# Parts of q and k read back once per part, and the transposed scores' exponentials masked by GpSimd instead of mask matmuls

## The diff under test

The DRAM scratch of q is laid out by half, part, channel of a head, head and token, so that one partition of the stack reads one long row. Each part has its own semaphore; the parts 0 and 1 are stored first, then part 0 is read back, part 2 stored when it is there, and parts 1 and 2 read. One DMA fills all the rows of the q stack that hold the same part (nine reads of each half instead of twelve). The mask matmul of `probs` is left out; GpSimd sets the exponentials outside the window to zero in place with one affine select for each block, and `pv` waits for those. All places in the order of the steps are new numbers.

```diff
-    "qkd": ([-5.536, 5.834], 0),
-    "qks": ([-2.869, 7.483], 0),
+    "qkd": ([-4.579, 1.373], 0),
+    "qks": ([-0.314, 7.059], 0),
...
-    "probs": ([7.149, 10.74, 15.002, 18.826], 0.836),
-    "pv": ([10.019, 13.65, 18.264, 22.696], 0),
+    "probs": ([6.913, 11.01, 15.065, 18.877], 0.712),
+    "pv": ([9.926, 14.112, 18.399, 22.105], 0),
...
+    ("probs", "pool"): 0.435,
...
 
-        q_dram = nc.dram_tensor("q_parts_dram", (3, D, NT * P), BF16).ap()
+        q_dram = nc.dram_tensor("q_parts_dram", (BATCH // HALF, 3, DH, HEADS, HCOLS), BF16).ap()
         k_dram = nc.dram_tensor("k_parts_dram", (3, GROUPS * DH, NT * P), BF16).ap()
         c_dram = nc.dram_tensor("c_dram", (STATE, NT * P), F32).ap()
         m_dram = nc.dram_tensor("max_dram", (3 * HEADS, NT * P), BF16).ap()
@@ -324,12 +325,13 @@
         alog_ok = sem("a_log_clamped")
         stats_ok, rstd_ok, xln_ok, xb_ok = (sem(n) for n in ("stats_ready", "rstd_ready", "xln_ready", "xb_ready"))
         q1_ok, q2_ok, q3_ok = (sem(n) for n in ("part1_ready", "part2_ready", "part3_ready"))
-        scr_w, st_ok = sem("parts_in_dram"), sem("stack_ready")
+        scr_w = [sem(f"part{i + 1}_in_dram") for i in range(3)]
+        st_ok = sem("stack_ready")
         m_ok, mdram, mrow_ok = sem("max_split"), sem("max_in_dram"), sem("max_rows_ready")
         da_rdy, dbu_ok, scan_ok, cm_ok, ns_ok = (sem(n) for n in ("dA_ready", "dBu_ready", "state_ready", "cs_ready", "summed"))
         z_stats, z_rstd, z_nmr, z_ok = (sem(n) for n in ("z_stats", "z_rstd", "z_nmr", "z_ready"))
         y_read, cw_ok, skip_ok = sem("y_read"), sem("conv_weights_ready"), sem("skip_weights")
-        x_dbl = sem("x_projected")
+        x_dbl, probs_ok = sem("x_projected"), sem("probs_masked")
         x2_ok, x2_late = sem("x_gated"), sem("x_gated_last")
         c_dr = sem("c_in_dram")
         c_ld = [sem(f"c_loaded{i}") for i in range(C_SLOTS)]
@@ -389,22 +391,36 @@
                              .to_broadcast([P, 1, UNITS, SEQ]))\
                   .then_inc(c_ld[n % C_SLOTS], 16)
 
+            def store_part(hf, i):
+
+                for m in range(2):
+                    sp.dma_start(q_dram[hf, i, :, 8 * m:8 * m + 8, :].rearrange("d h t -> h d t"), q_parts[i][:, m, :]).then_inc(scr_w[i], 16)
+                sp.dma_start(k_dram[i, :, hf * BANK:(hf + 1) * BANK], k_parts[i]).then_inc(scr_w[i], 16)
+
+            def load_part(hf, i):
+
+                rows = [s for s in range(len(Q_PARTS)) if Q_PARTS[s] == i]
+                sp.wait_ge(scr_w[i], 16 * 3 * (hf + 1))
+                sp.dma_start(q_st[hf][DH * rows[0]:DH * (rows[-1] + 1), :, :].rearrange("p h t -> p (h t)"),
+                             q_dram[hf, i].rearrange("(s d) h t -> s d (h t)", s=1).to_broadcast([len(rows), DH, HEADS * HCOLS])).then_inc(st_ok, 16)
+                for s in range(len(K_PARTS)):
+                    if K_PARTS[s] == i:
+                        sp.dma_start(k_st[DH * s:DH * (s + 1), :, hf * BANK:(hf + 1) * BANK],
+                                     k_dram[i, :, hf * BANK:(hf + 1) * BANK].rearrange("(g d) t -> d g t", d=DH)).then_inc(st_ok, 16)
+
             for step in order_of("sp"):
                 kind, *a = step
                 if kind == "qkd":
 
-                    hc = slice(a[0] * BANK, (a[0] + 1) * BANK)
-                    for i, ready in enumerate((q1_ok, q2_ok, q3_ok)):
+                    for i, ready in enumerate((q1_ok, q2_ok)):
                         sp.wait_ge(ready, 3 * (a[0] + 1))
-                        sp.dma_start(q_dram[i, :, hc].rearrange("(m p) t -> p m t", m=2), q_parts[i][:, :, :]).then_inc(scr_w, 16)
-                        sp.dma_start(k_dram[i, :, hc], k_parts[i]).then_inc(scr_w, 16)
+                        store_part(a[0], i)
                 if kind == "qks":
-                    hc = slice(a[0] * BANK, (a[0] + 1) * BANK)
-                    sp.wait_ge(scr_w, 16 * 6 * (a[0] + 1))
-                    for s in range(len(Q_PARTS)):
-                        rows = slice(DH * s, DH * (s + 1))
-                        sp.dma_start(q_st[a[0]][rows, :, :], q_dram[Q_PARTS[s], :, hc].rearrange("(h d) t -> d h t", d=DH)).then_inc(st_ok, 16)
-                        sp.dma_start(k_st[rows, :, hc], k_dram[K_PARTS[s], :, hc].rearrange("(g d) t -> d g t", d=DH)).then_inc(st_ok, 16)
+                    load_part(a[0], 0)
+                    sp.wait_ge(q3_ok, 3 * (a[0] + 1))
+                    store_part(a[0], 2)
+                    load_part(a[0], 1)
+                    load_part(a[0], 2)
                 if kind == "maxT":
                     b = a[0]
                     bc = slice(b * SEQ, (b + 1) * SEQ)
@@ -473,7 +489,7 @@
                     g.tensor_tensor(rstd[:, ts], nmr[:, ts], half_neg[:, ts], ALU.pow).then_inc(rstd_ok, 1)
                 if kind == "qk2":
                     if a[0] == 1:
-                        pool.wait_ge(scr_w, 16 * 6)
+                        pool.wait_ge(scr_w[2], 16 * 3)
                     for i in range(3):
 
                         n = 3 * a[0] + i
@@ -500,6 +516,16 @@
                         i = KD * n + k
                         pool.wait_ge(scan_ok, i + 1)
                         g.tensor_tensor(s_t[:, i % STATE_SLOTS, :], s_t[:, i % STATE_SLOTS, :], c_sb[:, n % C_SLOTS, :], ALU.mult).then_inc(cm_ok, 1)
+                if kind == "probs":
+
+                    b, gr = a
+                    for i, (kt, qt) in enumerate(BLOCKS):
+                        pool.wait_ge(*emptied(("p", b, gr, i)))
+                        pr = pt[:, 3 * gr + i, :].rearrange("p (j q) -> p j q", j=QG)
+                        if kt == qt:
+                            g.affine_select(pr, pr, [[0, QG], [1, P]], ALU.is_ge, zero, 0, -1).then_inc(probs_ok, 1)
+                        else:
+                            g.affine_select(pr, pr, [[0, QG], [-1, P]], ALU.is_gt, zero, 0, 1).then_inc(probs_ok, 1)
                 if kind == "xb":
 
                     b = a[0]
@@ -604,7 +630,7 @@
 
                         b = bank(("q", hf, i) if i < 2 else ("k", hf))
                         if hf == 1 and i == 0:
-                            act.wait_ge(scr_w, 16 * 6)
+                            act.wait_ge(scr_w[0], 16 * 3)
                         if i < 2:
                             s.activation(q_parts[0][:, i, :], b[:, :], ACT.Copy).then_inc(q1_ok, 1)
                         else:
@@ -615,6 +641,8 @@
                                  b[:, 0:256].rearrange("p (tg d) -> p tg d", d=DH), ACT.Copy).then_inc(freed["act"], 1)
                 if kind == "qk2":
                     hf = a[0]
+                    if hf == 1:
+                        act.wait_ge(scr_w[1], 16 * 3)
                     for i in range(3):
                         act.wait_ge(*emptied(("q", hf, i) if i < 2 else ("k", hf)))
                         if i < 2:
@@ -684,7 +712,8 @@
                     if b >= 1 and g == 0:
                         act.wait_ge(filled, fill_no[("pv", b - 1, 1)] + 1)
                     if b == 0 and g == 2:
-                        act.wait_ge(scr_w, 16 * 12)
+                        for stored_part in scr_w:
+                            act.wait_ge(stored_part, 16 * 6)
                     for i in range(len(BLOCKS)):
                         s.activation(pt[:, 3 * g + i, :], bank(("p", b, g, i))[:, :], ACT.Exp, scale=0.25).then_inc(freed["act"], 1)
                 if kind == "pv":
@@ -1123,7 +1152,7 @@
                     b, c = a
                     if c == 0:
                         pe.wait_ge(ld_g, 80)
-                        pe.wait_ge(st_ok, 16 * 12 * (b // 2 + 1))
+                        pe.wait_ge(st_ok, 16 * 9 * (b // 2 + 1))
                     for i in range(3):
                         q, h, nh = MAX_BANKS[3 * c + i]
                         bk = bank(("s", b, 3 * c + i))
@@ -1150,14 +1179,12 @@
                         pe.wait_ge(kones, 16)
                     for i, (kt, qt) in enumerate(BLOCKS):
                         bk = bank(("p", b, g, i))
-                        m = msk[:, 3:4, :] if kt == qt else msk[:, 0:1, :]
                         k0, q0 = b * SEQ + kt * P, b % HALF * SEQ + qt * P
-                        mm(bk[:, :].rearrange("p (j q) -> p j q", j=QG), id_b, m.to_broadcast([P, QG, P]), True, False)
                         mm(bk[:, :].rearrange("p (j q) -> p j q", j=QG), k_st[0:STACK + 3, g, k0:k0 + P],
-                           q_st[b // HALF][0:STACK + 3, g * QG:(g + 1) * QG, q0:q0 + P], False, True).then_inc(filled, 1)
+                           q_st[b // HALF][0:STACK + 3, g * QG:(g + 1) * QG, q0:q0 + P]).then_inc(filled, 1)
                 if kind == "pv":
                     b = a[0]
-                    pe.wait_ge(*emptied(("p", b, 3, 2)))
+                    pe.wait_ge(probs_ok, len(BLOCKS) * GROUPS * (b + 1))
                     for q in range(TPB):
                         bk = bank(("pv", b, q))
                         ks = [i for i, (kt, qt) in enumerate(BLOCKS) if qt == q]
```

(71 more changed lines are left out.)

## The computation

```python
scores = jnp.einsum('btgqd,bsgd->bgqts', Q, K) / jnp.sqrt(jnp.float32(D))
allowed = (j <= i) & (i - j < SWA_SIZE)
scores = jnp.where(allowed[None, None, None], scores, NEG_INF)
p = jax.nn.softmax(scores, axis=-1)
att = jnp.einsum('bgqts,bsgd->btgqd', p, V).reshape(B, T, M)
...
def step(state, inp):
    d, b, c, u = inp
    dA = jnp.exp(d[..., None] * A)
    state = state * dA + (d * u)[..., None] * b[:, None, :]
    y = jnp.einsum('bdn,bn->bd', state, c)
    return (state, y)
...
x = x + attn(layernorm(x)); x = x + xattn(ctx, layernorm(x)); x = x + ffn(layernorm(x))
```

## The kernel as it stood

| | |
|---|---|
| time, median of 3 runs | 298.34 us (295.71 to 299.68) |
| profiled execution: its time, its span | 298.04 us, 296.1 us |
| PE busy | 253.2 us, 86% |
| DVE busy | 215.9 us, 73% |
| ACT busy | 201.1 us, 68% |
| POOL busy | 167.7 us, 57% |
| mask matmuls, PE, x96 | 37.2 us, mean 387 ns |
| share of the chain of waits: PE, ACT, DVE | 61%, 17%, 10% |

### Its profile

How to read it: one execution, slowest core, us unless ns; L and a number is a source line. 1 busy time by engine, 2 the same in 40 slices (tenths; PEclk the granted TensorE clock), 3 DMA queues, 4 the chain that set the end, 5 groups by cost and what they waited for, 6 DMA issues and landing times.

```text
span 296.1 us, 4476 instructions
## 1 busy us (share of the span) xinstructions
PE 253.2 (86%) x1486; PEld 182.3 (62%) x1490; DVE 215.9 (73%) x397; ACT 201.1 (68%) x366; POOL 167.7 (57%) x185
## 2 busy tenths in 40 slices
PE   7589787499999999898999998898899959875645
PEld 7465675286677775576587765476748847574223
DVE  0235559258669883998899779789848897897980
ACT  2057799045485798579807996899589578936861
POOL 2020839307784982495819821969399668981420
PEclk9699999699999999999999999999999999979975
DMA  6906799706016999230301011101130203000001
GB/s 231 326 3 130 255 123 107 108 2 215 0 35 216 130 119 165 57 127 1 92 25 57 16 51 28 57 15 35 55 79 13 72 1 101 8 0 18 20 0 37
DMA packets 20425, 23.16 MB, mean 78 GB/s; under 512 B 1895, under 2 KB 19375, under 8 KB 20015
## 3 DMA queue, kind: packets, MB, share of 16 engines
q1 hardware_dynamic: 19388, 21.05, 32.5%
q10 hardware_dynamic: 1014, 1.83, 1.7%
HBM read 19.69 MB, written 3.18 MB: 77 GB/s over the span
## 4 chain that ended last, share of the span: by engine, by line
PE 61%; ACT 17%; DVE 10%; issue 8%; DMA 2%; SPq 0%; DVEq 0%; ACTq 0%
PE ring L1004 35%; PE d_bu L1004 15%; PE y_acc L1042 6%; ACT q_part L754 3%; ACT d_a L591 3%; ACT pt L689 3%; DVE s_t L902 2%; DMA pt<-in_convw 2%; PE ring L1237 2%; ACT q_half L748 1%; DVE ff_hmax L981 1%; ACT L591 1%; ACT L666 1%; DVE q_half L970 1%; DVE q_half L975 1%
## 5 line engine op out<-in xcount | busy, mean ns | idle before, releaser
L502 POOL TENSOR_TENSOR s_t<-s_t,c_sb 128x512 f32<-128x512 f32 x64 | 80.8, 1285 | 32.4 <-DVE s_t L902 32.3
L902 DVE TENSOR_TENSOR_SCAN s_t<-d_a,d_bu 128x512 f32<-128x512 f32 x64 | 74.3, 1204 | 7.5 <-ACT d_a L591 4.4
L1004 PE MATMUL d_bu<-diag,dtuT 128*128 128x256 f32 x256 | 61.7, 382 | 3.5 <-DVE s_t L902 2.9
L591 ACT ACTIVATE d_a<-dt_sb,a_neg 128x255 f32<-128x255 f32 x128 | 54.2, 505 | 0.1
L1004 PEld LDWEIGHTS d_bu<-diag,dtuT 128*128 128x128 f32 x256 | 46.5, 190 | 11.8 <-DVE s_t L902 4.0
L1004 PE MATMUL ring<-msk 128*128 128x512 bf16 x96 | 37.2, 387 | 8.2 <-issue 6.7
L866 DVE TENSOR_REDUCE m_neg<-ring 128x2 f32<-128x512 f32 (+1 forms) x48 | 30.1, 681 | 13.1 <-PE ring L1004 13.1
L1042 PE MATMUL y_acc<-id_f,s_t 128*128 128x128 f32 x256 | 34.9, 282 | 0.0
L1042 PEld LDWEIGHTS y_acc<-id_f,s_t 128*128 128x128 f32 x256 | 30.9, 147 | 4.1 <-issue 1.2
L689 ACT ACTIVATE pt<-ring 128x512 f32<-128x512 f32 x48 | 25.1, 602 | 7.8 <-PE ring L1004 7.7
L492 POOL TENSOR_SCALAR_AFFINE_SELECT diag<-bT 128x512 f32<-128x512 f32 x32 | 20.6, 647 | 3.2 <-ACT bT L636 3.2
(11 more groups left out here) (158 smaller groups left out, 456.1 us busy)
## 6 DMA issues: line engine op xcount, KB each, us to landing
c_sb<-c_dram SPq DMA_DIRECT2D x32, 256.0 KB, 3.9
q_half<-q_parts_dram SPq DMA_DIRECT2D x12, 256.0 KB, 10.1
q_parts_dram<-q_part SPq DMA_DIRECT2D x6, 256.0 KB, 3.9
x_sb<-in_x SPq DMA_DIRECT2D x2, 512.0 KB, 11.5
wtmp<-in_w1T SPq DMA_DIRECT2D x1, 1024.0 KB, 5.4
wtmp<-in_w2T SPq DMA_DIRECT2D x1, 1024.0 KB, 4.8
wtmp<-in_w3T SPq DMA_DIRECT2D x1, 1024.0 KB, 7.1
out_dram<-x SPq DMA_DIRECT2D x8, 128.0 KB, 1.7
```

The lines of the kernel that those rows point to most:

```text
L502: g.tensor_tensor(s_t[:, i % STATE_SLOTS, :], s_t[:, i % STATE_SLOTS, :], c_sb[:, n % C_SLOTS, :], ALU.mult).then_inc(cm_ok, 1)
L591: s.activation(d_a[:, i % 4, j * SEQ + 1:(j + 1) * SEQ], dt_sb[:, k, b * SEQ + 1:(b + 1) * SEQ], ACT.Exp, scale=a_neg[:, k * STATE + row + ...
L902: v.tensor_tensor_scan(s_t[:, i % STATE_SLOTS, :], d_a[:, i % 4, :], d_bu[:, i % DBU_SLOTS, :], 0.0, ALU.mult, ALU.add).then_inc(scan_ok, 1)
L1004: return nc.tensor.matmul(o, w, m, start=first, stop=last)
```

## Timing with the edit

The kernel now needs 11.3% more time.

The changed kernel takes 331.28 us (median of 4 runs, 330.31 to 332.70) against 298.03 us before: a ratio of 1.113, 95% interval 1.104 to 1.121. It is 33 us slower. The profiled execution has a span of 328.4 us.

What follows compares the result with a forecast made beforehand. It took the wait for the stack reads and TensorE, fullest engine in the transposed scores, as limits, GpSimd becoming one too. 298.3 less 5 (reads), 5 (masks) and about 1 (engines that follow) gave 287 us, between 277 and 299.

Steps and rivals of the forecast that it cites:

- The reads save 5 of the 6.48 us in which TensorE waits for the stack: Before the first score matmuls: reading each q/k part once written, in nine long-row transfers, saves 5 of TensorE's 6.48 us idling.
- The mask matmuls are worth 10.5 us of TensorE, of which half come through: Transposed scores, roughly 100 to 200 us: removing 48 mask matmuls at 0.218 us frees 10.5 us of TensorE; 5 us gained.
- GpSimd goes to 94 of the 100 us between 100 and 200 and PV waits for it: Transposed scores: 48 selects at 0.67 us add 32 us, GpSimd rises from 62.4 to about 94 us, PV matmuls wait.
- the engines that follow: Last term of the sum: about 1 us more saved for engines that follow, no place in the kernel given.
- The way to a slower kernel that was named: GpSimd's idle time only half usable, 16 us of masks lengthen the scan: about 304 us; slower by over 2%: 0.16.

## Review

### Why the prediction was wrong

The prediction was 287 us, between 277 and 299; measured were 331.28 us, against 298.03 before.

The main cause is the shape of the new reads. With nothing but the new store and read of the parts put into the kernel before, in its old order and with its mask matmuls, the kernel took 330.37 us (one run) beside 298.54: 32 us. One DMA fills all copies of a part, with the copies as the outermost dimension: three, two and one. For three and two copies the transfer is then carried by about as many of the 16 DMA engines. While those reads ran, the share of the DMA engines was 0.19 to 0.21, at 56 to 64 GB/s, and at their end, with rows left on one engine alone, 0.06 at 25 GB/s. TensorE stood still 15.35 us before the first scores, where it had been 6.48, and 14.01 us in the second half, there behind ScalarE, which itself waited 16.10 us for the stores of the parts. The last pieces of these stores came late behind the reads: in the first half 25 of 34 landings (semaphore events as pieces arrive) of the third part's store came by 41.6 us and the last at 57.5. With each copy read by its own DMA, 16 partitions outermost, and all else as in the changed kernel, the share of the DMA engines rose to 1.10 (overlapping packets count twice), the stops shrank from 15.35 to 0.51 us and from 14.01 to 2.37, by 26.5 us together, and the time fell from 331.28 to 304.73 us, by 26.6.

The Trainium skill's page "DMA: Bandwidth & Descriptors" states the limit on the engines (section Rules for kernel authors): "an outermost dim of size c < 16 — e.g. a leading zero-stride broadcast of c copies — confines the whole DMA to at most c engines". The trace agrees for three and two copies, with a share of 0.19 to 0.21, about three engines of 16. The read of one copy, whose outermost dimension beyond the one of size 1 is 16 partitions, went out at 437 GB/s.

Step by step:

- The reads save 5 of the 6.48 us in which TensorE waits for the stack: this step failed. The prediction counted transfers and the length of their rows (nine of long rows are better than twelve of 1 KB pieces) and not over how many DMA engines each is spread. The idea under it was right in direction and too large: in the old order, with each copy read by its own DMA, reading each part as soon as it is written gave 296.4 us, 0.9884 of before (0.9828 to 0.9939), about 3 us, and 3.49 of the 6.48 us stop remained.
- The mask matmuls are worth 10.5 us of TensorE, of which half come through: this step failed too. With each copy read by its own DMA, the otherwise changed kernel took 304.73 us with the selects on GpSimd and 301.93 with the mask matmuls back, and TensorE's busy time differed by 3.0 us (253.9 and 256.9) and not by 10.5, at a mean granted clock of 0.927 and 0.946. In the old order the selects alone took the kernel from 298.54 to 313.45 us (ratio 1.049, 1.0418 to 1.0563).
- GpSimd goes to 94 of the 100 us between 100 and 200 and PV waits for it: this holds in part. In the changed kernel with each copy read by its own DMA, GpSimd was busy 80.6 of these 100 us (18.04 + 23.21 + 20.02 + 19.35), and no wait of TensorE for a select shows; why the selects are not a gain there stays open. With the selects alone in the old order GpSimd was busy 23.11 of 25 us in one stretch, and the first batch's PV matmuls waited 7.49 us for the last select; the rest of the 15 us lost was not found.
- The new order of the steps has no term in the prediction, and the 1 us counted as saved for "the engines that follow" is shown by no row and no run. Two kernels with the mask matmuls and with each copy read by its own DMA, which differ in the order alone, took 301.93 us in the new order and 296.4 us in the old one, 1.0117 (1.0079 to 1.0155) and 0.9884 (0.9828 to 0.9939) of the kernel before: the new order costs about 2%.
- The way to a slower kernel that was named, GpSimd holding up the scan to 304 us, is not the one that occurred. With the mask matmuls put back into the changed kernel in place of the selects, and the reads left as they are, the time was 334.53 us (one run).
- The range did not hold the time, since none of its terms had the DMA engines in it.

### What to carry to other kernels

Before a few large DMAs replace many small ones, look at the outermost dimension of each: merging copies of a tile into one DMA with the copies outermost took the transfers from a DMA share of 0.95 to 1.10 to about 0.2, and the slow reads held up stores that were issued after them in the same queue. In the profile such a loss has a plain face: all engines idle, nothing full, and here a DMA share of 0.06 to 0.21. Work moved off the busiest engine has to be priced with what it does to the engine that takes it: here the 48 matmuls saved on TensorE shortened the kernel in neither order, and in the old order 48 selects made PV wait for GpSimd. And a new order of the steps that comes with a change is a change of its own, which here cost about 2%.

### What the runs showed of the hardware that was not expected

- Two reads of k of 64 KB each, behind reads of q that one to three DMA engines carried, kept the issuing queue for 9.39 and 13.44 us, where a pair took 0.89 us with each copy read by its own DMA. The third part's read came later still: the queue waited 7.6 us more in the first half for the end of that part's store.
- One DMA engine alone moved 24 to 25 GB/s with rows of 16 KB (share 0.06 in both kernels that show it).
- One engine that lags holds a transfer over all engines. In the changed kernel two reads of 256 KB, issued at 58.83 us and just after, had 14 of their 16 landings by 63.1 and 63.8 us and the last at 71.2 and 71.8.
- The same selects cost 15 us in one order of the steps and about 3 us in another.
